# Transposing the negated maxima in the visits of slots 3 and 9 instead of 1 and 7

**Profile.** The page is one execution under the profiler, slowest core; times in us unless marked ns, Lnnn a source line. Parts: engine busy times, 40 slices in busy tenths (PEclk is TensorE's granted clock), DMA queues, the critical chain, the costliest instruction groups (busy, mean ns, idle before and its releaser), DMA issues.

```text
span 568.9 us, 12782 instructions
## 1 busy us (share of the span) xinstructions
PE 521.8 (92%) x4556; PEld 364.4 (64%) x4556; DVE 453.3 (80%) x1495; ACT 311.5 (55%) x611; POOL 189.1 (33%) x368
## 2 busy tenths in 40 slices
PE   3778799999999999999999999999997988999995
PEld 0566675666676566667666676654653676878884
DVE  4758789889988988997998888796842789788754
ACT  6611467666666766766767666685852352314040
POOL 2250143422323522332353232235733781323200
PEclk9989699999999999999999999996987998999998
DMA  8727534673672947738366495586672542405022
GB/s 279 266 85 113 74 43 76 134 113 62 92 95 39 128 119 94 93 64 108 55 88 95 65 114 75 90 147 192 227 256 88 171 111 44 138 6 154 13 75 74
DMA packets 47062, 61.96 MB, mean 109 GB/s; under 512 B 8821, under 2 KB 24501, under 8 KB 46999
## 3 DMA queue, kind: packets, MB, share of 16 engines
q1 hardware_dynamic: 43702, 50.91, 47.9%
q0 software_dynamic: 3296, 10.23, 5.1%
HBM read 26.91 MB, written 8.66 MB: 63 GB/s over the span
## 4 chain that ended last, share of the span: by engine, by line
PE 63%; DVE 11%; DMA 5%; issue 4%; POOL 3%; ACT 3%; SPq 1%; ACTq 0%; DVEq 0%; POOLq 0%
PE bank L486 14%; PE bank L465 11%; PE bank L1068 10%; PE bank L409 9%; PE bank L490 8%; PE bank L425 5%; DVE bank L696 3%; PE bank L476 2%; DMA X<-in_x 2%; ACT PR L650 1%; DMA KS<-KE 1%; PE bank L1061 1%; POOL PR L815 1%; SPq L916 1%; PE bank L448 1%
## 5 line engine op out<-in xcount | busy, mean ns | idle before, releaser
L696 DVE CUSTOM_DVE_ANT_0 bank<-bank,tri 128x512 f32<-128x512 f32 (+3 forms) x512 | 241.2, 512 | 40.6 <-PE bank L409 36.9
L650 ACT ACTIVATE PR<-bank 128x512 f32<-128x512 f32 (+1 forms) x384 | 192.2, 529 | 87.3 <-PE bank L425 83.9
L815 POOL TENSOR_SCALAR_AFFINE_SELECT PR<-PR 128x256 f32<-128x256 f32 x256 | 98.6, 422 | 260.5 <-ACT PR L650 260.5
L409 PE MATMUL bank<-KS,QS 48*128 48x512 f32 (+3 forms) x512 | 143.0, 340 | 8.9 <-DVE MB L696 3.5
L425 PE MATMUL bank<-QS,KS 50*128 50x512 f32 (+3 forms) x512 | 137.9, 354 | 4.1 <-DMA QS<-MT 2.5
L486 PE MATMUL bank<-HT,WQ 64*128 64x512 f32 (+1 forms) x372 | 109.7, 404 | 2.4 <-DVE HT L1579 2.3
L486 PE MATMUL bank<-HT,WK 64*128 64x512 f32 (+1 forms) x372 | 108.8, 403 | 0.0
L409 PEld LDWEIGHTS bank<-KS,QS 48*128 48x128 f32 x512 | 88.2, 190 | 30.3 <-issue 13.7
L425 PEld LDWEIGHTS bank<-QS,KS 50*128 50x128 f32 x512 | 81.9, 190 | 18.8 <-ACT PR L650 9.5
L465 PE MATMUL bank<-PR,V 128*17 128x512 f32 (+3 forms) x1024 | 85.3, 453 | 1.2 <-POOL PR L815 1.2
L696 DVE DVE_READ_ACCUMULATOR2_ANT MB<- 128x1 f32 x512 | 71.8, 140 | 0.0
(11 more groups left out here) (137 smaller groups left out, 560.9 us busy)
## 6 DMA issues: line engine op xcount, KB each, us to landing
QS<-QE SPq DMA_DIRECT2D x90, 128.0 KB, 4.4
KS<-KE SPq DMA_DIRECT2D x90, 128.0 KB, 6.5
ao_dram<-AO SPq DMA_DIRECT2D x16, 256.0 KB, 3.1
AON<-ao_dram POOLq DMA_DIRECT2D x4, 1024.0 KB, 6.3
wm_late<-in_wmod POOLq DMA_DIRECT2D x8, 512.0 KB, 7.6
X<-in_x SPq DMA_DIRECT2D x16, 256.0 KB, 3.5
out<-T SPq DMA_DIRECT2D x16, 256.0 KB, 2.0
XH<-in_x SPq DMA_DIRECT2D x3, 1024.0 KB, 7.3
```

The source lines that it names most:

```text
L409: mm = nc.tensor.matmul(MX[ring_bank[entry]][:, off:off + n], QS[rows(h, 48), f, j, qb * 128:(qb + 1) * 128], KS[rows(h, 48), f, j, 0:n], ...
L650: nc.scalar.activation(PR[:, gi, 2 * h + jj, FILL_OFF[s]:FILL_OFF[s] + n], ST[h][:, 0:n], ACT.Exp, scale=HD ** -0.5).then_inc(s_ex[h], 1)
L696: last = nc.vector.tensor_tensor_reduce(out=bank_[:, off:off + n], in0=bank_[:, off:off + n], in1=tri[:, L - n:L], scale=1.0, scalar=NEG, ...
L815: last = nc.gpsimd.affine_select(out=part, in_=part, compare_op=ALU.is_ge, fill=0.0, base=0, pattern=[[0, 2], [1, 128]], channel_multiplie ...
```

**Starting point.**

| what | value |
|---|---|
| time, median of 3 runs | 571.12 us (571.03 to 571.42) |
| profiled execution: its own time | 570.63 us |
| profiled execution: span of its trace | 568.9 us |
| TensorE (PE) busy | 521.8 us, 92% |
| VectorE (DVE) busy | 453.3 us, 80% |
| ScalarE (ACT) busy | 311.5 us, 55% |
| GpSimd (POOL) busy | 189.1 us, 33% |
| mean granted TensorE clock | 0.964 of full speed |

**Reference program.**

```python
sa, ca, ga, sb, cb, gb = (mod[:, 0], mod[:, 1], mod[:, 2], mod[:, 3], mod[:, 4], mod[:, 5])
h = _layernorm(x, axis=-1) * (1 + ca) + sa
# attention of h: 32 heads of 16
scores = jnp.einsum('bhqd,bhkd->bhqk', q, k) / math.sqrt(hd)
scores = jnp.where(causal, scores, -jnp.inf)
att = jax.nn.softmax(scores, axis=-1)
out = jnp.einsum('bhqk,bhkd->bhqd', att, v)
x = x + ga * (out @ Wo.T + bo)
h = _layernorm(x, axis=-1) * (1 + cb) + sb
x = x + gb * (h @ W_base.T + b_base + gated LoRA of 4 experts)
```

**Patch.** The transpose of the maxima of a group, its copy to MT and the issue of its transfers move from the visits of slots 1 and 7 to those of slots 3 and 9. There they come behind the second half of P·V and ahead of the transpose of the output. The slots in which the order of the heads is turned over, and in which the score of head 1 waits for the copy to MT, move from 2 and 8 to 4 and 10. SyncE's issue moves with them in its own order of slots.

```diff
 def max_heads(k):
-    return (1, 0) if k in (2, 8) else (0, 1)
+    return (1, 0) if k in (4, 10) else (0, 1)
...
                 pe.wait_ge(s_ex[h], at(b, 48, 12 * o + k))
-                if h == 1 and k in (2, 8):
-                    pe.wait_ge(s_mtd, min(8 * b + 2 * o + (2 if k == 2 else 3), 2 * NU))
+                if h == 1 and k in (4, 10):
+                    pe.wait_ge(s_mtd, min(8 * b + 2 * o + (2 if k == 4 else 3), 2 * NU))
...
         def pe_max_transpose(pe, b, e):
             pe.wait_ge(s_nm, at(b, 8, e + 1))
-            pe.wait_ge(s_ex[1], max(48 * b + 6 * e - 4, 0))
+            pe.wait_ge(s_ex[1], max(48 * b + 6 * e - 2, 0))
...
             if k == 7 and o >= 0:
                 pe_pv(pe, b, 2 * o, PV_ORDER[:2])
-            if k == 1 and o >= 0:
+            if k == 3 and not first:
+                pe_pv(pe, b, 2 * o - 1, PV_ORDER[2:])
+            if k == 9 and o >= 0:
+                pe_pv(pe, b, 2 * o, PV_ORDER[2:])
+            if k == 3 and o >= 0:
                 pe_max_transpose(pe, b, 2 * o + 1)
-            if k == 7 and not final:
+            if k == 9 and not final:
                 pe_max_transpose(pe, b, 2 * o + 2)
             if k == 3 and not first:
-                pe_pv(pe, b, 2 * o - 1, PV_ORDER[2:])
                 pe_out_transpose(pe, b, 2 * o - 2)
-            if k == 9 and o >= 0:
-                pe_pv(pe, b, 2 * o, PV_ORDER[2:])
             if k == 9 and not first:
                 pe_out_transpose(pe, b, 2 * o - 1)
...
-            if k == 1 and o >= 0:
+            if k == 3 and o >= 0:
                 act_max_rows(act, b, 2 * o + 1)
-            if k == 7 and not final:
+            if k == 9 and not final:
                 act_max_rows(act, b, 2 * o + 2)
...
-            if k == 1 and o >= 0:
+            if k == 3 and o >= 0:
                 sp_max_rows(sp, b, 2 * o + 1)
-            if k == 7 and not final:
+            if k == 9 and not final:
                 sp_max_rows(sp, b, 2 * o + 2)
```

**After the run.** Slower: a run takes 5.7% more time than it did.

| | median | range | ratio to the kernel before, 95% interval |
|---|---|---|---|
| before | 571.08 us | 569.43 to 571.42 | |
| after | 607.7 us | 599.62 to 610.21 | 1.0571 (1.0492 to 1.065) |

The ratio leaves out two disturbed executions with a lower granted clock (608.64 and 610.21 us), and the profile shown here is of the second of them, so its sums are somewhat above the median. 5.7% of 571.1 us are 32.6 us. The profile's lines stand one line number higher than before (L697 is the former L696, L924 the former L923).

A forecast was written before the change was run, and what follows sets the result against it. The prediction took TensorE to bound the attention phase, so that the change acts only through its waits. Its terms summed as -9 + 9 + 4 - 2 = +2 us, giving 573 us, range 564.5 to 580.

The forecast's parts named there:

- what moves: Attention phase: no work removed, only TensorE's waits change, through turn of heads, exponential conflict and later rows of maxima.
- Rows of maxima too late, 4 us at about eight places: Slots with little projection work, load of x ahead in queue: rows late by 0.3 to 1 us, 4 us lost.
- The 2 us for the landing: Rows of maxima: landing perhaps 2 us after transpose, copy and issue, in all 3.9 of 4.1 us.
- Gain of 9 us at slots 3 and 9: Turn of heads leaves slots 2 and 8, ending same-bank waits: 0.3 us back at some 30 places, 9 us.
- loss of 9 us at slots 5 and 11: Score waits for a larger exponential: 0.15 to 0.2 us at slot 11, 0.45 at 5; 31 places, 9 us.
- the 2 us for merged visits: ScalarE: merged visits save about 2 us of waits.
- the strongest way to a faster kernel: Waits at slots 5 and 11 hidden, rows in time: 563 us; chance 0.4 for faster by over 0.2%.

**Why the prediction was wrong.**

**Main cause.** The kernel became 5.7% slower, 33 us, above all because the transfers that bring the next unit's heads (its rows of queries and keys) into QS and KS start about 2.0 us later and land behind their deadline, in ten units out of sixteen. Delaying these transfers alone in the kernel before, by about 2 us and with nothing else changed, took 591.0 us, 18.9 us more. Moving only the transpose of slot 1 to slot 3, which puts the rows of maxima ahead of the head transfers in SyncE's program, took 590.8 us, 21 us more, in which the waits for rows of maxima grew too, by 4.9 us. Moving only the one of slot 7 to slot 9, where no head transfers stand, took 574.7 us, 4 us more. What the full change lost beyond these 25 us arose mostly where the two meet: at the two loads of x (1 MB) the late heads pushed the load back and the load the rows of maxima, and with the load issued behind those rows the changed kernel took 596.4 us, and its two half units 9.4 us less in the traces (half unit: the stretch from one output transpose to the next). By the ratios, whose intervals overlap, that is 1.1% or 6 us. In the traces the nine half units with late heads grew by 29.6 of the 39.6 us of the span; of the rest the start up to the first output transpose takes 4.9 us and the last batch 6 us.

- **The step that failed: what moves.** The prediction named three things that move (the slots where the order of the two heads turns over, the conflict with the exponential there, and the rows of maxima) and left out the fourth: everything that SyncE issues behind the rows in slot 3. It asked whether the moved transfer would be in time, and not what stands behind it in the same in-order program. There stood twelve transfers that, in the unit shown, take from 302.21 to about 317.0 us, 15 us, with the first score that reads them at 317.45: a margin of 0.4 to 0.5 us (0.3 to 1.2 us in the ten units that came to wait) against a delay of 2.03 us. The wait was 1.59 us. The profile of before had no wait there, since a margin that is just met leaves no row.
- **Rows of maxima too late, 4 us at about eight places.** Right in kind, and too small. The prediction added up 3.9 us for transpose, copy, issue and landing out of 4.1 us available, and in ordinary half units the rows were in time. The 2 us for the landing in this sum came from no row; with GpSimd issuing the rows and no head transfers beside them, 1.9 to 4.2 us were measured. But the idle time ahead of the transposed scores (L425) that ends on these rows was 2.5 us and became 15.2 us, at five places. At the load of x the waits were 2.6 and 2.1 us and not 0.3 to 1 and went away with the load issued behind the rows. One of 2.6 us stands in the first unit, where the rows now come behind head transfers. In the last batch there were two, of 2.7 and 5.3 us, while GpSimd loads weights; three half units there grew by 5.7 and 5.3 us and shrank by 5.0. That these loads hold the rows up is argued and not shown.
- **Gain of 9 us at slots 3 and 9 and loss of 9 us at slots 5 and 11.** This held roughly. With only the later transpose moved, the stretch from output transpose to output transpose that holds slot 9 went from 11.16 to 10.83 us (turn at slot 8 gone: 0.33 us gained, where 0.3 was said), and two that hold slot 11 grew by 0.15 and 0.17 us (0.15 to 0.2 was said). With only the earlier one moved, the stretch that holds slot 5 went from 11.16 to 11.38 us: 0.22 us lost, where 0.45 was said. With the full change, half units without a wait for a transfer took 11.07 instead of 11.16 and 12.00 instead of 12.14 us. The part of the kernel that the sum described most closely is worth about 0.1 us per half, 2 to 3 us in all, and faster. No run shows the 2 us for merged visits by themselves.
- **The clock was left out.** In the profiled execution TensorE's busy time rose by 13.4 us at the same instructions, a third of the growth of the span. That is not a fixed price: with only the earlier transpose moved, and nearly the same idle time ahead of the scores for the maxima, it rose by 1.8 us, and with only the head transfers delayed by 6.4 us. A gap of 1.6 us was followed by 9.0 us at a mean granted clock of 0.81; in that stretch projections of 512 columns took 0.63 us where they take 0.39 at full clock. The Trainium skill, "TensorE: Matmul & The Clock Gate", Part 1, says that the gate has just two working levels, 1.2 and 2.4 GHz, that half rate is the default and that activity releases it. The trace agrees: the granted clock was 1.00 up to the gap and 0.50 from 345.2 to 348.0 behind it. With the load of x moved, the same gap, 1.61 us long, was followed by a clock of 1.00; with only the earlier transpose moved, one of 1.79 us was followed by 0.81 again.
- **The range** of 564.5 to 580 us came from adding terms of which each was a wait of its own; it had no room for a chain of transfers that is late in ten units out of sixteen. Its lower end also lies above the 563 us that the prediction itself named for the strongest way to a faster kernel.

The two groups of transfers also disturb each other. With GpSimd issuing the rows of maxima in the changed kernel, the idle time ahead of the maxima's scores fell from 21.2 to 6.6 us, but the time rose to 621.9 us, since the rows for slot 6 then came 4.1 us after their issue. Beside no head transfers the same queue landed such rows in 2.2 to 3.6 us, beside them in 3.9 to 5.0 us. What stays open is what each part of the last batch's 6 us comes from.

**What to carry to other kernels.**

When an issue of a transfer moves to a later place in an in-order program, list what stands behind it there: each of those transfers inherits both the wait and the issue time. Find for each the first instruction that needs it, and compute the margin as last issue + time to landing against the start of the user; a page of the profile without a wait says only that the margin was not negative; here it was 0.3 to 1.2 us in ten units. The Trainium skill, "DMA: Bandwidth & Descriptors", section "Anatomy of one DMA — SWDGE (gpsimd) path", says that DMA engines do not wait on semaphores and that a wait always stands at the issuing sequencer; the trace agrees for SyncE's issues: the wait ahead of two issues of 8 KB each, at 328.30, held back twelve of 128 KB until 329.62.

**What was not expected of the hardware.**

- "issue" as the releaser of a wait can be a late transfer: most of the gaps ahead of L409 carry that label, while the last KS transfer landed at 344.5 us and the matmul started at 344.63.
- A gap in TensorE can cost more than its length, and need not: a gap of 1.59 us made a half unit 3.7 us longer (14.99 against 11.30), through 9 us at a mean granted clock of 0.81, while in the run with the load of x moved a gap of 1.61 us at the same slot made it 2.2 us longer (13.46), at a clock of 1.00.
- The twelve head transfers need about 15 us from first issue to last landing in both kernels, with the DMA engines busy for 0.93 (after) and 0.95 (before) of the stretch in which the last ones land. Starting them 2.03 us later, against the output transpose, moved the landing by 2.1 us.
- Two transfers of 8 KB took 3.9 to 5.0 us to land beside the head transfers of another queue, and 2.2 to 3.6 us without them.
